# Causal mask of the diagonal score tiles: a VectorE minimum on the exponentials in place of a TensorE addition to the scores

### What is the reference?

```python
# x: 8 sequences x 2048 x 1024
q = rope(x @ Wq + bq); k = rope(x @ Wk + bk); v = x @ Wv + bv     # 16 heads of 64
scores = jnp.einsum('bqhd,bkhd->bhqk', q, k) * scale               # scale = 1/8
causal = jnp.tril(jnp.ones((s, s), bool))
scores = scores + jnp.where(causal, 0.0, -10000.0)
attn = jax.nn.softmax(scores, axis=-1)
ctx = jnp.einsum('bhqk,bkhd->bqhd', attn, v).reshape(b, s, h * hd)
x = layernorm(x + ctx @ Wo + bo)
x = layernorm(x + mixture_of_experts(x))
```

### Which lines change?

The four matmuls by the identity that add -10000 above the diagonal are gone, and scores of every step signal ScalarE directly. The table `tri` now holds 0 where a key lies behind its query and 3e38 elsewhere. VectorE takes the minimum of the exponentials and this table, in place, over 128 columns of each of the two heads, in one instruction for each diagonal step. It does so in its loop over steps, ahead of the norms, evacuations and reciprocals of the pair that follows. The weighing of a diagonal step waits for the minimum instead of the exponential.

```diff
+DIAG = [kt >= 4 * w for _j in range(8) for w in range(4) for kt in range(NKT[w])]
+def diagonals(s):
+    return sum(DIAG[:s])
...
-                               start=True, stop=(kt < 4 * w), skip_group_check=True)
-            if kt < 4 * w:
-                mm.then_inc(sc_mm, 1)
-
-        def mask(s):
-            j, w, kt = place(s)
-            c0 = 128 * (kt - 4 * w)
-            if c0 >= 0:
-                for h in range(2):
-                    mm = pe.matmul(pS[s % 2][:, 512 * h + c0:512 * h + c0 + 128], identb[:, :], tri[:, :],
-                                   start=False, stop=True, skip_group_check=True)
-                mm.then_inc(sc_mm, 1)
+                               start=True, stop=True, skip_group_check=True)
+            mm.then_inc(sc_mm, 1)
...
-            pe.wait_ge(exp_rdy, s + 1)
+            if kt >= 4 * w:
+                pe.wait_ge(msk_rdy, diagonals(s) + 1)
+            else:
+                pe.wait_ge(exp_rdy, s + 1)
...
             scores(s)
             scores(s + 1)
-            mask(s)
-            mask(s + 1)
             while done < GOAL[s + 1]:
...
+        def mask(s):
+            if DIAG[s]:
+                c0 = 512 - WIDTH[s % STEPS]
+                e = et[s % 4].rearrange("p (h c) -> p h c", h=2)[:, :, c0:c0 + 128]
+                dve.wait_ge(exp_rdy, s + 1)
+                dve.tensor_tensor(e, e, bass.AP(tri, 0, [[128, 128], [0, 2], [1, 128]]),
+                                  ALU.min).then_inc(msk_rdy, 1)
...
         for s in range(NSTEP + 2):
+            if s % 2 == 0 and 2 <= s <= NSTEP:
+                mask(s - 2)
+                mask(s - 1)
             if norms and s >= norms[0][0]:
                 norm_x2(norms.pop(0)[1])
...
-    ins["tri"] = ca(np.where(a[None, :] < a[:, None], -10000.0, 0.0).astype(bf))
+    ins["tri"] = ca(np.where(a[None, :] < a[:, None], 0.0, 3.0e38).astype(bf))
```

More of the change, by code:

```diff
@@ L398, in build_nc @@
     exp_rdy = sem("exp_rdy")
+    msk_rdy = sem("msk_rdy")
     av_mm = sem("av_mm")
```

### What does the profiler show before the change?

The page is one execution under the profiler, slowest core; times in us unless marked ns, Lnnn a source line. Parts: engine busy times, 40 slices in busy tenths (PEclk is TensorE's granted clock), DMA queues, the critical chain, the costliest instruction groups (busy, mean ns, idle before and its releaser), DMA issues.

```text
span 2415.1 us, 42632 instructions; the slowest of 8 cores (2385.2 to 2415.1 us)
## 1 busy us (share of the span) xinstructions
PE 2286.7 (95%) x16148; PEld 1425.5 (59%) x16148; DVE 541.0 (22%) x851; ACT 826.5 (34%) x1368; POOL 862.6 (36%) x885
## 2 busy tenths in 40 slices
PE   6999999886999997999999999999999999999997
PEld 3444443333666665666666666666666666666664
DVE  2555665573121110000000000000000000000464
ACT  2566666634232221222222222222222222222222
POOL 4545454662013032333333333333333333331342
PEclk9999999998999999999999999999999999999999
DMA  9988788266602299999911197398951599917763
GB/s 166 134 108 106 104 112 127 62 183 227 202 1 36 52 150 185 178 180 171 197 51 39 47 178 162 71 174 183 177 139 42 106 195 178 202 52 266 257 227 122
DMA packets 110851, 334.95 MB, mean 139 GB/s; under 512 B 51776, under 2 KB 52160, under 8 KB 88640
## 3 DMA queue, kind: packets, MB, share of 16 engines
q0 software_dynamic: 78576, 255.91, 57.4%
q1 hardware_dynamic: 32080, 76.32, 9.7%
HBM read 917.65 MB, written 83.93 MB: 415 GB/s over the span
## 4 chain that ended last, share of the span: by engine, by line
PE 88%; DVE 3%; issue 3%; DMA 2%; another core or an unknown queue 2%; ACT 1%; POOL 1%; SPq 0%; DVEq 0%; POOLq 0%; ACTq 0%
PE pS L1141 35%; PE pP L1123 24%; PE pC L1123 12%; PE pP L959 4%; PE pC L1057 3%; PE pS L1027 3%; PE pM L1061 2%; PE pP L936 2%; PE pP L995 1%; DMA rows<-x 1%; DMA xst<-x 1%; DVE sumS L1383 1%; PE pM L1156 1%; PE pS L1039 1%
## 5 line engine op out<-in xcount | busy, mean ns | idle before, releaser
L1141 PE MATMUL pS<-wsl,hb 128*128 128x512 bf16 x3968 | 892.6, 379 | 18.1 <-DMA wsl<-w2r,iw 15.9
L1123 PE MATMUL pP<-xT,wsl 128*128 128x256 bf16 x5296 | 648.4, 274 | 13.9 <-DMA wsl<-w1r,iw 6.1
L1141 PEld LDWEIGHTS pS<-wsl,hb 128*128 128x128 bf16 x3968 | 387.6, 98 | 442.3 <-issue 21.7
L1123 PEld LDWEIGHTS pP<-xT,wsl 128*128 128x128 bf16 x5296 | 518.0, 98 | 100.0 <-issue 16.8
L1265 ACT ACTIVATE hb<-pP,b1e 128x256 bf16<-128x256 f32 x491 | 233.9, 476 | 649.4 <-PE pP L1123 643.7
L1237 ACT ACTIVATE et<-pS,cst 128x1024 bf16<-128x1024 f32 (+1 forms) x320 | 298.1, 985 | 169.6 <-PE pS L1039 86.5
L1123 PE MATMUL pC<-xT,wsl 128*128 128x256 bf16 x2640 | 344.6, 274 | 6.7 <-DMA wsl<-w1r,iw 5.2
L835 POOL DMA_INDIRECT wsl<-w1r,iw x161 | 159.1, 988 | 378.5 <-PE pP L1123 208.4
L1123 PEld LDWEIGHTS pC<-xT,wsl 128*128 128x128 bf16 x2640 | 258.8, 98 | 50.4 <-issue 7.9
L835 POOL DMA_INDIRECT wsl<-w2r,iw x161 | 159.1, 988 | 338.2 <-PE pS L1141 295.7
L1265 ACT ACTIVATE hb<-pC,b1e 128x256 bf16<-128x256 f32 x245 | 116.7, 476 | 335.4 <-PE pC L1123 333.0
(11 more groups left out here) (164 smaller groups left out, 1341.4 us busy)
## 6 DMA issues: line engine op xcount, KB each, us to landing
wsl<-cvs POOLq DMA_DIRECT2D x32, 1024.0 KB
ysd<-yev SPq DMA_DIRECT2D x46, 512.0 KB
cvs<-w1r POOLq DMA_DIRECT2D x8, 1024.0 KB, 16.0
cvs<-w2r POOLq DMA_DIRECT2D x8, 1024.0 KB, 16.5
cve<-w1r POOLq DMA_DIRECT2D x8, 1024.0 KB, 13.3
cve<-w2r POOLq DMA_DIRECT2D x8, 1024.0 KB, 12.9
rows<-x SPq DMA_DIRECT2D x16, 512.0 KB, 5.9
x2d<-rows SPq DMA_DIRECT2D x16, 512.0 KB, 4.1
```

Source lines behind the costliest of these rows:

```text
L1123: mm = pe.matmul(ring[q % 3][:, 0:256], w[:, c * 1024 + k * 128:c * 1024 + k * 128 + 128], xT[:, k * S + col0:k * S + col0 + 256], start=( ...
L1141: mm = pe.matmul(pS[t][:, nn * 512:nn * 512 + 512], h[:, kc * 256 + t * 128:kc * 256 + t * 128 + 128], w[:, kc * 1024 + nn * 512:kc * 1024 ...
```

### How long did it take before?

| | us |
|---|---|
| time, median of the runs | 2412.07 (the two lowest 2406.78 and 2412.07) |
| profiled execution, its own time | 2416.68 |
| its span on the slowest core | 2415.1 (the eight cores: 2385.2 to 2415.1) |
| TensorE matmuls busy | 2286.7 (95% of the span) |
| VectorE busy | 541.0 (22%) |
| ScalarE busy | 826.5 (34%) |
| GpSimd busy | 862.6 (36%) |
| mask matmuls (L1039), on TensorE | from 70.7 to 525.1 in the span |
| mean granted TensorE clock | 0.99 |

### What was predicted before the run?

TensorE was taken to bound attention, busy 96.68 of 100 us. Sum: 2412.1 - 14.7 (masks) - 2 (exponentials) + 3 (late evacuations) = 2398.4 us; predicted 2399 us, between 2389 and 2410 us.

### Did it help?

The edit cost 0.72% of the run time.

The changed kernel takes 2426.55 us, the kernel before 2411.93 us in the same runs: a ratio of 1.0072, with a 95% interval of 1.0044 to 1.0100. In some executions the cores of one die run at a lower clock and the time is some per cent longer: ratios leave these out, medians beside them do not. The ratio makes 17 us more (the two medians differ by 14.6 us), where 13 us less had been forecast. The profiled execution of the changed kernel has a span of 2415.9 us, so the two profiled executions alone would hide the difference; the stretch in which the change acts does not. From the start of the first scores to the start of the last pair's, attention on core 5 took 454.5 us before (70.19 to 524.67) and takes 471.6 us after (70.00 to 541.55), 17.1 us more.

A forecast was written before the change was run, and what follows sets the result against it.

The forecast's parts named there:

- the new link: Exponential, minimum, weighing in diagonal steps: mostly hidden, each minimum at most 422 ns, 128 of them at most 54 us on VectorE.
- 1.76 us of slack: In the diagonal pair shown, time from the exponentials' end (307.27) to TensorE's weighing (309.03); two minima take at most 0.84 us.
- The nearest row: Profile row of a VectorE operation with 256 columns at 422 ns, taken as upper bound for one minimum.
- the 100 us that the prediction looked at: Attention from 250 us on: TensorE busy for 96.68 us, VectorE for 55.48 us.
- VectorE's queue: Minima stand ahead of their pair's evacuations; some evacuations behind a reciprocal come late, costing TensorE another 3 us.
- The gain of the removal: Four mask matmuls leave TensorE's queue in each of 64 diagonal pairs: 0.23 us each, 14.7 us, all on the path.
- earlier exponentials: Diagonal exponentials start after their own scores; only the last head's first windows gain, about 0.5 us in four pairs: 2 us.
- The strongest way to a slower kernel: Minima behind reciprocals and evacuations stall TensorE 0.84 us in each of 64 pairs: 2451 us; slower by over 2%: chance 0.02.

### Why was the prediction wrong?

**The main cause: the minimum is held while GpSimd works.** The step that failed is the cost and the wait of the new link: the prediction took a VectorE minimum of 256 columns as 0.42 us at most and two of them as hidden in 1.76 us of slack between exponential and weighing. The median was indeed 284 ns, but the mean was 621 ns and the longest 6797 ns. 41 of the 128 minima began while a GpSimd operation on tensors was running, took 0.59 us or more, and ended 0.15 to 0.16 us after a GpSimd operation ended; none of the others took over 294 ns. TensorE waited 29.6 us for the minima. With an operation in the same place of the queue that GpSimd doesn't hold (a reduction of the same elements, never over 421 ns), attention from first to last scores took 452.2 us in place of 471.6 us. That is 19.4 us, more than the 17.1 us by which the change lengthened it. The reduction is longer than an undisturbed minimum (409 against 284 ns), so this is if anything an underestimate.

**Two places carry it.** In each middle pair of heads minima meet the additions and multiplications that GpSimd does for rotary embedding and context; where two of these follow each other (1.26 and 1.30 us), one pair of steps goes from 1.91 to 3.18 us. In the last pair of heads one minimum sat behind three bias additions, for 6.8 us. With those additions cut to one column, in this kernel and in the one before, it took 0.28 us, and the change then cost 9.1 us in attention instead of 17.1 us. Of the 19.4 us, 12.4 us lie in the first seven pairs of heads and 7.0 us in the last.

By the Trainium skill, page "SBUF — State Buffer", section "SBUF: two separate sides", VectorE and GpSimd share a pair of SBUF ports as an exclusive lock: an operation of VectorE in a two-port mode, or with two SBUF inputs against a GpSimd operation that reads SBUF, waits until the other's instruction is done. The traces agree for two inputs: the two-input minimum took up to 6.80 us beside GpSimd additions of 2.3 us that read SBUF. A one-input minimum against a constant, in place, put in its stead, took up to 6.61 us; that it ran in a two-port mode is likely from its 156 ns at best against 222 ns, and not shown by itself. By that rule the time comes out slower, as measured. The page has the lock held until the other's instruction is done; 40 of the 41 long minima agree with that, and one was held over three instructions that followed each other, where the measurement decides.

By the Trainium skill, page "VectorE: DVE Perf Modes", section "The perf-mode tier table (the rule you actually need)", a reduction has only the plain 1x mode. The run agrees: the reduction took 409 ns for the 256 elements for which an undisturbed minimum took 222 to 294 ns. It has one input and, by that table, no two-port mode, so the rule above would not have it wait, and none of the 128 was held.

**The nearest row was not a near one.** The 422 ns were those of an operation with the same number of columns, whose one large input lies in PSUM, and it kept that time (at most 425 ns in the kernel after) though 25 of 52 began beside a GpSimd operation on tensors. VectorE's reciprocals, one input and in place in SBUF, kept their 0.93 us as well, so no VectorE row of attention before showed an operation that is held. The row gave the right size of the work, and nothing on what a fast operation between SBUF and SBUF meets. GpSimd was busy for 49 us of the 100 us that the prediction looked at.

**VectorE's queue: right in kind, small in size.** The prediction gave 3 us for evacuations of the projections that come late. With the held time taken out (the reduction in the minimum's place) the link through VectorE still cost 8.4 us over no mask at all, 443.8 to 452.2 us. It was not evacuations: those waits stayed at about 9 us. It was operations behind a window's two copies of 0.68 us, and the context copy itself coming late. Moved ahead of the copies, the operations were waited for once instead of 14 times, and the stretch took 447.7 us; the wait for the context copy doubled, from 5.0 to 10.0 us.

**The gain of the removal: right by the pair, a little too large in sum.** The forecast was 0.23 us in each of 64 pairs, 14.7 us, and 2 us more from earlier exponentials. With the mask taken out and nothing put in its place, the 56 pairs in the first seven pairs of heads gave 0.22 us each on average, 12.4 us together. The last pair of heads gave 1.7 us back: the output projection waits longer for the normalised context (4.8 us in place of 2.7 us) and the weighing for the context copy (2.7 us in place of 1.0 us over attention and output projection). So attention gained 10.7 us on core 5. Of the 2 us from earlier exponentials, the last head pair's first four diagonal pairs show 0.7 us: they gave 1.7 us together, where four times 0.23 us are 0.9 us. The whole kernel took 2398.91 us, 0.9942 of before (0.9925 to 0.9958).

**The sum, as measured on core 5 from the first scores of attention to the last.** Removal -10.7 us; a link through VectorE in the chosen place +8.4 us; the minimum held by GpSimd +19.4 us: +17.1 us. The forecast had -16.7, +3 and nothing. By the medians of the eight cores the three are -12.0, +7.4 and +19.0 us: +14.4 us. The time grew by 0.72%, 17 us by the ratio.

**The strongest way to a slower kernel** was told in the prediction as minima stuck behind reciprocals and evacuations, 0.84 us in each of 64 pairs, 2451 us. The place of the loss (the weighing's wait for the minimum) was right. The cause wasn't, and the loss sat in few pairs with 0.3 to 7 us each, while most diagonal pairs kept their gain.

**What stays open.** TensorE's clock stood at its lower level for some 10 us behind the wait of 6.66 us (granted 0.50 and 0.54 from 475 to 485 us). What that alone costs was not separated from the wait. Why one minimum was held over three GpSimd instructions, where 16 others got through between two that followed each other without a gap, is open. So is which property of the reduction, its slower pace or its two columns of output, frees it. Nor was it tried whether the 3.9 us left with the operation moved up come from VectorE's added work as such, or could be regained by another order.

### What carries over to other kernels?

Before work moves to VectorE, ask where its operands lie and what GpSimd does in the same microseconds: a fast operation from SBUF to SBUF beside GpSimd work, such as the minimum here, is priced by its own time plus what is left of GpSimd's instruction, and a median near the expected value says nothing about it. A slower operation can be the cheaper one: the reduction, 409 ns long, was never held. So read minimum, median and maximum of a group, and lay the longest ones beside GpSimd's timeline. Slack read at one pair of a loop holds for that pair: the link through another engine has to be followed at the points where that engine has its long work, here a window's end and the last heads.

### What did the runs show of the hardware?

- A VectorE minimum with two SBUF inputs (128x256, bf16), started 0.3 us behind a GpSimd addition, took 6.80 us: it was held over three GpSimd instructions of 2.3 us in a row, and not only over the one that ran. The 40 other long minima of that core ended 0.15 to 0.16 us after the one that ran. Undisturbed a minimum takes 222 to 294 ns.
- A one-input operation in place on the same elements (156 ns at best) was held as long, 6.61 us. A one-input reduction (409 ns) never was, though 77 of 128 began beside the same GpSimd work. Evacuations from PSUM kept their 0.42 us and the reciprocals in place in SBUF their 0.93 us, before and after.
- In the course of 6.66 us without a matmul TensorE's granted clock fell to its lower level, and matmuls of 512 columns took 0.64 us in place of 0.38 to 0.41 us until about 485 us, some 10 us behind the wait.
